# The first tile of a recurrent block: its transposes by DMA, and one weight cast ahead of a statistics step

**Trace summary.** One profiled execution on the slowest core, in us unless ns is written; L12 is line 12 of the kernel. 1 busy time (PEld: TensorE's weight loads), 2 busy tenths in 40 slices (PEclk: granted clock), 3 DMA queues, 4 the chain that ended last, 5 costly groups with the idle time before them and its releaser, 6 DMA issues.

```text
span 1630.4 us, 26352 instructions; the slowest of 8 cores (1622.2 to 1630.4 us)
## 1 busy us (share of the span) xinstructions
PE 1601.1 (98%) x9174; PEld 744.1 (46%) x9174; DVE 1076.6 (66%) x1837; ACT 467.2 (29%) x817; POOL 196.4 (12%) x387
## 2 busy tenths in 40 slices
PE   6999899999999999999999999999999999999998
PEld 3444444445444444444444444444444444444454
DVE  5565765767657587565875758648586485864856
ACT  2243212343124321253211532114311243112421
POOL 3220401113011030110200012000110002100000
PEclk9999999999999999999999999999999999999999
DMA  9999859998999579997558564563655425554223
GB/s 173 175 168 183 151 131 186 175 157 164 218 191 183 142 150 228 221 195 210 155 143 217 123 220 131 184 174 105 172 137 191 151 91 154 151 194 142 78 57 119
DMA packets 120640, 264.58 MB, mean 162 GB/s; under 512 B 62207, under 2 KB 66624, under 8 KB 115136
## 3 DMA queue, kind: packets, MB, share of 16 engines
q0 software_dynamic: 24704, 85.54, 34.0%
q1 hardware_dynamic: 78096, 91.05, 20.0%
q10 hardware_dynamic: 17712, 86.31, 16.2%
HBM read 290.98 MB, written 42.47 MB: 205 GB/s over the span
## 4 chain that ended last, share of the span: by engine, by line
PE 88%; DMA 4%; DVE 3%; issue 2%; DVEq 1%; ACT 1%; POOL 0%; ACTq 0%; SPq 0%; POOLq 0%
PE PB L1439 19%; PE PB L1402 18%; PE PB L1407 18%; PE PB L1732 7%; PE PB L1709 7%; PE PB L1577 6%; PE PB L1654 3%; PE PB L1670 3%; DMA sb_gu<-w_gu 2%; PE PB L1457 1%; DVE sb_xin L1069 1%; DMA sb_wd<-w_fd 1%; PE PB L1612 1%; DMA sb_xin<-x 1%; PE PB L1524 1%
## 5 line engine op out<-in xcount | busy, mean ns | idle before, releaser
L1402 PE MATMUL PB<-sb_xnT,sb_gu 128*128 128x512 bf16 x1536 | 363.7, 380 | 3.5 <-DVE sb_hall L997 2.1
L1407 PE MATMUL PB<-sb_xnT,sb_gu 128*128 128x512 bf16 x1536 | 362.9, 379 | 0.0
L1439 PE MATMUL PB<-sb_wd,sb_hall 128*128 128x512 bf16 x1536 | 344.2, 381 | 5.3 <-DMA sb_wd<-w_fd 5.1
L1069 DVE SCALAR_TENSOR_TENSOR sb_xin<-PB,sb_xb,sb_dT 128x512 bf16<-128x512 f32 x320 | 217.8, 743 | 135.4 <-PE PB L1457 134.0
L799 ACT ACTIVATE sb_scr<-PB 128x512 bf16<-128x512 f32 x192 | 113.8, 597 | 528.2 <-PE PB L1407 508.7
L1407 PEld LDWEIGHTS PB<-sb_xnT,sb_gu 128*128 128x128 bf16 x1536 | 150.3, 98 | 181.2
L1439 PEld LDWEIGHTS PB<-sb_wd,sb_hall 128*128 128x128 bf16 x1536 | 148.3, 98 | 178.8 <-issue 8.9
L1402 PEld LDWEIGHTS PB<-sb_xnT,sb_gu 128*128 128x128 bf16 x1536 | 141.6, 98 | 184.6 <-issue 29.9
L997 DVE SCALAR_TENSOR_TENSOR sb_hall<-PB,sb_scr 128x512 bf16<-128x512 f32 x192 | 130.9, 685 | 112.9 <-ACT sb_scr L799 112.9
L808 ACT ACTIVATE sb_wc<-PB 128x512 bf16<-128x512 f32 x64 | 38.2, 597 | 340.1 <-PE PB L1439 340.1
L1732 PE MATMUL PB<-sb_ring,sb_xin 128*128 128x512 bf16 x512 | 113.1, 379 | 0.0
(11 more groups left out here) (163 smaller groups left out, 1561.8 us busy)
## 6 DMA issues: line engine op xcount, KB each, us to landing
sb_gu<-w_gu POOLq DMA_DIRECT2D x85, 512.0 KB, 16.3
sb_ring<-kept_ring ACTq DMA_DIRECT2D x34, 1024.0 KB, 6.6
sb_gu<-kept_gu ACTq DMA_DIRECT2D x65, 512.0 KB, 3.7
sb_xin<-x SPq DMA_DIRECT2D x48, 512.0 KB, 7.4
sb_wd<-kept_wd ACTq DMA_DIRECT2D x21, 768.0 KB, 8.1
kept_gu<-sb_gu SPq DMA_DIRECT2D x24, 512.0 KB, 10.2
sb_ring<-w_g POOLq DMA_DIRECT2D x20, 512.0 KB, 18.6
sb_ring<-w_v POOLq DMA_DIRECT2D x16, 512.0 KB, 14.5
```

What stands on the lines that cost most here:

```text
L1069: e.scalar_tensor_tensor(out=sb_xin[:, p, c, :], in0=PM[j][:], scalar=sb_xb[:, n, c:c + 1], in1=sb_dT[:, c, :], op0=ALU.add, op1=ALU.mult) ...
L1402: e.matmul(GB[p][:], sb_gu[:, sl, 0, c, :], sb_xnT[:, c, :], start=(c == 0), stop=(c == NC - 1))
L1407: i = e.matmul(UB[p][:], sb_gu[:, sl, 1, c, :], sb_xnT[:, c, :], start=(c == 0), stop=(c == NC - 1))
L1439: i = e.matmul(PB[u % 2][:], sb_hall[:, hc, 128 * t:128 * t + 128], sb_wd[:, wd_slot_of(half, g), j, :], start=(k == 0 and j == 0), stop=( ...
```

**Timings so far.**

| what | value |
|---|---|
| median of 3 runs | 1630.55 us (1630.03 to 1630.85) |
| the profiled execution's own time | 1631.97 us |
| its span on the slowest core | 1630.4 us |
| spans of the 8 cores | 1622.2 to 1630.4 us |
| PE busy | 1601.1 us (98%) |
| DVE busy | 1076.6 us (66%) |
| ACT busy | 467.2 us (29%) |
| POOL busy | 196.4 us (12%) |

**Computes.**

```
x  = hidden_states                      # (16, 2048, 1024) float32
xn = layernorm(x)
s  = recurrent(xn)                      # token shift, 5 low-rank mixes, r/k/w/v/g projections,
                                        # chunked decay recurrence (chunk 32, 4 heads),
                                        # group norm (DV = 256), gate by silu(g), product with o_w
h  = silu(xn @ w_gate.T) * (xn @ w_up.T)   # hidden 3072, int32 weights / 127
g  = silu(h @ w_down.T)
out = x + s * g
```

**Modification.**

`XB0` goes from 1 to 0, so `by_dma(it)` holds for the first tile too: SP issues its eight transposes, TensorE's `xn_transpose` and `og_transpose` and the copies `copy_xnT` and `copy_ogT` fall away in that tile. In POOL's program the two casts of group 0 of the second-half down weights are issued ahead of the second block's `gn_rstd`; groups 1 and 2 stay behind it.

```diff
-XB0 = 1
+XB0 = 0
...
             for t in range(NST):
                 if nxt and t < 3:
                     ln_rstd(it + 1, t + 1)
+                if t == 1 and it == 0:
+                    cast_wd(1, 0, 0)
+                    cast_wd(1, 0, 1)
                 gn_rstd(it, t)
                 if t == 1 and it == 0:
-                    for g in range(3):
+                    for g in (1, 2):
                         cast_wd(1, g, 0)
                         cast_wd(1, g, 1)
...
             for t in range(NST):
                 if it == 0 and t in (1, 2):
                     out_and_kv(it, t)
-                    xn_transpose(it + 1, t)
+                    if not by_dma(it):
+                        xn_transpose(it + 1, t)
                     scores(it, t + 1)
```

**Predicted.** TensorE, busy 98% of the span, was taken as the bound. Gains of 1.8 us from transposes, 2.5 us from earlier weights and up to 0.7 us from shrinking waits made about 5 us: 1625.5 us, range 1620.5 to 1630.0.

**Outcome.** The kernel now needs 1.1% more time.

| what | before | after |
|---|---|---|
| median | 1630.38 us | 1649.83 us |
| ratio of after to before | | 1.011 (95% interval 1.0097 to 1.0123) |
| span of the profiled execution, slowest core | 1630.4 us | 1647.3 us |
| spans of the 8 cores | 1622.2 to 1630.4 us | 1617.3 to 1647.3 us |
| PE busy | 1601.1 us | 1600.3 us |

The kernel became slower: 1.1% of 1630.4 us are 17.9 us. The median of after stands above 1.011 times that of before because it still holds two disturbed runs, which the ratio leaves out; the ratio is what counts here. Differences between kernels in microseconds are worked out from the ratios, as shares of 1630.4 us.

The account below looks back on a forecast made before the run.

Parts of the forecast that it names:

- what contention was allowed to do: First-tile DMA transposes beside the casts: 1.7 us of all DMA engines each, giving back likeliest 1 to 2 us.
- the strongest way to the other side: First tile: transposes behind saturated casts arrive late for the output product or push the last cast past 204 us: 1632.5 us.
- TensorE's gain from eight sets of transposes fewer: First tile: eight sets of transposes leave TensorE, 0.45 us each, 3.6 us in all; four sets, 1.8 us, gained outright.
- the early cast: First tile: POOL issues two second-half down casts 3.9 us earlier, near 178.8; the last group lands 2 to 3 us earlier.

**Why the prediction was wrong.**

**Direction.** Forecast was 1625.5 us, 5 us faster; measured was 1.1% slower, 17.9 us. The main cause: in the first tile the gated outputs' DMA transposes run beside POOL's weight casts and land up to 40.4 us after their issue, where the same transpose takes 3.0 to 3.9 us when the casts' traffic is left out. TensorE cannot go on without them and stood 20.02 us for one on the slowest core, about four times the 5.14 us of waits that the change set out to shorten. With the ten casts shrunk to a few columns, the changed kernel took 1622.4 us; with full casts it was 1.1% slower than before.

**The failed step: what contention was allowed to do.** The prediction priced a transpose as 1.7 us of all DMA engines and let it only give back 1 to 3 us of the down casts' earlier landing. That TensorE would wait for a transpose itself stood in its sum at nothing; it was named as the strongest way to the other side, at 1632.5 us, with a chance of 0.07 for any slower time. What failed was the price of latency. Beside casts the second block's transpose took 8.1 to 40.4 us to land. On the slowest core the packet times of SP's queue added up to 23.6 us of all 16 engines for 0.50 MB, about 47 us per MB; over the whole span before, 91.05 MB took 20.0% of 1630.4 us, 3.6 us per MB. Over the whole span after, that queue's packet times made 21.9% of 1647.3 us, 34.7 us more for eight more transposes: 4.3 us each and not 1.7 us (cores 3 and 5, the slowest of each). The trace before had the DMA engines full in this stretch, 1.04 and 1.05 in the column ahead of the last (core 3; span, busy times by engine, granted clock, DMA share, GB/s):

```profile
185.00:200.00 15.00, 13.69 (x108) 7.22 (x107) 12.45 (x30) 4.09 (x7) 7.09 (x14) 1.00 1.04 138
200.00:215.00 15.00, 11.17 (x58) 5.76 (x57) 5.52 (x11) 2.22 (x3) 0.00 (x0) 0.77 1.05 184
```

The gated outputs of the later tiles, transposed by DMA already, showed a spread on that core:

```profile
L477 SPq DMA_TRANSPOSE sb_ogT<-sb_gate x13: 1217/1247/12224, 382.5 to 1574.3; - x13
...
DMA to landing us min/median/max: 3.0/3.7/16.5
```

A trace that says 16.5 us is a warning that the price isn't fixed. But 16.5 us would still have been in time: the transpose went out at 188.39 us on the slowest core and TensorE came for it at 209.05 us. What was missing is the count of the casts issued around it.

**TensorE's gain from eight sets of transposes fewer: right in size, lost in the waits.** It was put at 3.6 us. The first tile's loop shows it, taken from its first product to its last output product, on each core. With the early cast alone the loop took 73.5 to 73.8 us; with the transposes by DMA and the ten casts shrunk it took 70.6 us on six cores, on most of these with 0.5 us of waits for other engines: about 3.4 us less work. Before, the loop took 75.4 to 81.7 us, and in the changed kernel 72.4 to 99.0 us. Every kernel took 156.8 to 161.3 us ahead of the loop and 1387.5 to 1390.2 us behind it, so the difference arises in the loop. On core 5 of the changed kernel 24.8 of the 99.0 us were waits, on core 7 only 2.0 of 72.4 us; the 3.8 us by which the rest differs, 74.2 against 70.4 us, go with a mean granted clock of 0.879 against 1.000.

**The early cast: issued when forecast, and worth more alone than thought.** The casts were forecast near 178.8 us and went out at 178.43 us. The last group was forecast 2 to 3 us earlier and TensorE got it at 202.47 us against 204.22 us, 1.75 us earlier; on another core of the changed kernel it landed only at 206.5 us. With the early cast alone and the transposes left on TensorE the kernel took 1624.3 us, 7.0 us faster: the waits of 1.31 and 3.83 us went, and so did the slow restart behind them.

**The two parts don't add.** Alone, the early cast gains 7.0 us and the DMA transposes lose 7.0 us; together they lose 17.9 us, some 18 us more than the sum. The early casts put themselves beside the first block's transpose: without them it landed after 6.5 to 7.4 us on all cores, with them after 7.7 to 22.0 us. The next tile's four casts of the r and k weights then stand beside the second block's. Holding only these four back left 1641.7 us, since the first block's transpose was late (27.7 us, a wait of 19.9 us on the slowest core). Holding them back and issuing the down casts late again gave 1628.76 us, with no wait for a transpose over 1.8 us. That the same eight transposes cost nothing against the kernel before there shows that what they run beside is the cause, and not their number.

**The row transposes cost as well.** Those of the next tile's normalized rows are not needed until the loop's end, so they looked free. With the gated outputs back on TensorE and only the rows by DMA the kernel took 1631.38 us, 6.4 us more than with the early cast alone: the down casts landed as late as 206.1 us and TensorE waited up to 8.1 us in all for them. The transposes slow the casts as well.

**A transpose's own speed, and the casts beside it.** With the casts shrunk, a row transpose of 128x1024 bf16 values (256 KB) landed after 3.1 us on the slowest core, as did a store of 512 KB there. The Trainium skill, Advanced Engine Details and Errata, section X-Bar Transpose (TRN2), says that "TRN2 transpose DMAs are as fast as regular DMAs". In time to landing the trace agrees without the casts, for half the store's bytes; beside the casts it does not, with 40.4 us for a transpose, and the measurement decides. The Trainium skill, DMA: Bandwidth & Descriptors, section Queues, rings and completion order, says that an engine takes its queues in turn, a packet at a time; no run here shows the order of turns.

**Open.** Why a transpose takes so much longer beside a cast was not settled. Why it took 10 us on some cores and 40 us on others is settled only as far as an order of events. In the changed kernel the second block's transpose landed after 30.4 to 40.4 us on the four cores where the next tile's casts were issued 5.7 to 13.3 us before the last down cast landed, and after 8.1 to 14.8 us on the four where it was 0.5 to 3.2 us. With the DMA transposes alone it was 8.0 to 10.1 us on every core, and the transpose took 25.6 to 29.2 us. The first block's transpose landed after 7.7 to 11.3 us where the early cast was issued 2.4 us or more behind it, and after 8.6 to 27.7 us where it was less than 2 us (the changed kernel, and the one with the four casts held back). That small differences in time between the cores make the kernel uneven fits this but was not tested.

**What to carry to other kernels.**

Moving work from the engine that bounds the kernel to DMA pays only if the transfer's landing, in the traffic of that very stretch, comes before it is needed: take at least the longest landing that the trace shows for that kind, not the median, and count the casts in flight and issued soon after, as even the longest one of 16.5 us was too short here. Where two parts of a change use the same queues in the same stretch, run each alone; here the part that gained 7.0 us was hidden by the other. And read every core: the slowest one had a wait of 20.0 us where the fastest waited 0.4 us at the same place.

**What the runs showed of the hardware that was not expected.**

- The second block's DMA transpose, 128 rows, landed after 3.0 to 3.9 us with the casts shrunk, and after up to 40.4 us with them at full size. For the 0.50 MB that SP's queue moved in 30 us, the times of its packets added up to 23.6 us of all 16 engines, in part at the same time as the casts' packets.
- SP is held by the issue: on the slowest core 11.97 us for the second block's transpose and 16.4 us for the next, against 1.2 to 1.5 us for these two with the casts shrunk. What stands behind it in SP's order goes out late too; the row loads that went out at 207 us before went out at 217 us.
- The slowdown is uneven, 1617.3 to 1647.3 us between cores that run the same program, where before it was 1622.2 to 1630.4 us.
- After 20.02 us of idleness 16 products took 5.24 us and not 3.61 us; the mean granted clock of the stretch from 208 to 238 us was 0.66. The waits cost more than their length here: 3.8 us on the slowest core.
